# Attention scores with every head in its own group of 32 array rows

## What was changed

Every head now has 32 rows of its own: 24 for its parts, then two for the high and low part of the maximum, the rest of the eight multiply zeros. `key_pack` shrinks from 16 blocks to 4 and holds ones where no part is written; `query_pack` holds zeros there. A `scores` or `keyed` matmul contracts 32 rows, and two heads in neighbouring groups of rows are issued alternately into two banks, so both banks of a pair are filled together. The scores of a group are now eight matmuls of 256 columns instead of four of 512. The maximum is added to the queries by PE: an identity matmul copies `query_pack` into the bank and the two turned halves of the maximum are accumulated on it; ACT copies all 128 rows to `shifted_query`. The packing takes eight DMAs of 96 KB instead of one of 384 KB and four of 96 KB. The blocks of ones that ACT and DVE wrote at the start are gone, and the fetched expert rows get buffers of their own.

```diff
-PACKS = 1 + GH
+PACKS = 2 * GH
+QUAD = 32
...
-        key_pack = [sb(f"key_pack{p}", [P, HEADS, SEQ], F32R) for p in range(2)]
+        key_pack = [sb(f"key_pack{p}", [P, GROUPS, SEQ], F32R) for p in range(2)]
+        shifted_query = [sb(f"shifted_query{p}", [P, SEQ], F32R) for p in range(2)]
         v_ext = [sb(f"v_ext{p}", [P, TB, HEADS, VW]) for p in range(2)]
         row_max = [sb(f"row_max{p}", [P, TB, GH]) for p in range(2)]
-        max_parts = sb("max_parts", [P, TB, P])
+        max_parts = sb("max_parts", [P, TB, P], F32R)
...
-        got_space = key_pack[0][:].bitcast(F32).rearrange("p h t -> p (h t)")
-        got = [got_space[:, n * ROW:(n + 1) * ROW] for n in range(GOT)]
+        got = [sb(f"got{n}", [P, ROW])[:] for n in range(GOT)]
...
-                sp.dma_start(query_pack[p][0:GH * PR, :, :].bitcast(F32),
-                             spill[p][0].rearrange("(g j e) c t -> (j e c) g t", g=GROUPS, j=GH)).then_inc(packed[p], 16)
                 for j in range(GH):
-                    sp.dma_start(key_pack[p][PR * j:PR * j + PR, :, :].bitcast(F32).rearrange("r (g j) t -> r g j t", j=GH)[:, :, j, :],
-                                 spill[p][1].rearrange("(g j e) c t -> j (e c) g t", j=GH, g=GROUPS)[j]).then_inc(packed[p], 16)
-
-            sp.wait_ge(keys_zeroed[0], 1)
-            sp.wait_ge(keys_ones[0], 2)
+                    for n, tile in enumerate((query_pack[p], key_pack[p])):
+                        sp.dma_start(tile[QUAD * j:QUAD * j + PR, :, :].bitcast(F32),
+                                     spill[p][n].rearrange("(g j e) c t -> j (e c) g t", g=GROUPS, j=GH)[j]).then_inc(packed[p], 16)
+
+            sp.wait_ge(packs_set[0], 2)
             pack(Body(-1, True))
             load_x(slice(2 * FIRST_TILES, TILES), loaded_x)
-            sp.wait_ge(keys_zeroed[1], 1)
-            sp.wait_ge(keys_ones[1], 1)
+            sp.wait_ge(packs_set[1], 2)
...
-            pool.memset(key_pack[0][0:96, :, :].bitcast(F32), 0.0).then_inc(keys_zeroed[0], 1)
-            pool.memset(key_pack[1][0:96, :, :].bitcast(F32), 0.0).then_inc(keys_zeroed[1], 1)
+            for p in range(2):
+                pool.memset(key_pack[p][:].bitcast(F32), 1.0).then_inc(packs_set[p], 1)
+                pool.memset(query_pack[p][:].bitcast(F32), 0.0).then_inc(packs_set[p], 1)
...
+            def rows_of(j):
+                return slice(QUAD * j, QUAD * j + QUAD)
+
+            def scores(body, g, pair):
 
                 group = body.i * GROUPS + g
-                qt, pair = u // 2, u % 2
-                if g == 0 and u == 0:
+                if g == 0 and pair == 0:
                     pe.wait_ge(packed[body.p], (body.half(0) + 1) * 16 * PACKS)
-                at_least(pe, scores_drained, group * 4 + u - 1)
-                h = GH * g + 2 * pair
-                pe.matmul(score_bank[u % 2][:, :], query_pack[body.p][0:96, g, qt * P:(qt + 1) * P],
-                          key_pack[body.p][0:96, h:h + 2, :], start=True, stop=True).then_inc(scores_filled, 1)
-
-            def turn_max(body, name, group):
-
+                at_least(pe, scores_drained, group * GH + 2 * pair)
+                for qt in range(TB):
+                    for j in (2 * pair, 2 * pair + 1):
+                        last = pe.matmul(score_bank[j % 2][:, qt * SEQ:(qt + 1) * SEQ],
+                                         query_pack[body.p][rows_of(j), g, qt * P:(qt + 1) * P],
+                                         key_pack[body.p][rows_of(j), g, :], start=True, stop=True)
+                        if qt == TB - 1:
+                            last.then_inc(scores_filled, 1)
+
+            def turn_max(body, name, g):
+
+                group = body.i * GROUPS + g - 1
+                p, gg = (body.p, g - 1) if g else (1 - body.p, GROUPS - 1)
                 pe.wait_ge(max_lo, group + 1)
                 at_least(pe, turn_drained, body.before(name))
-                for t in range(TB):
-                    last = pe.transpose(turn_bank[:, t * P:(t + 1) * P], max_parts[:, t, :], ident[:])
+                pe.matmul(turn_bank[:, 0:SEQ], ident_r[:], query_pack[p][:, gg, :], start=True, stop=False)
+                for t in range(TB):
+                    last = pe.matmul(turn_bank[:, t * P:(t + 1) * P], max_parts[:, t, :], ident_r[:],
+                                     start=False, stop=t == TB - 1)
                 last.then_inc(turn_filled, 1)
 
-            def keyed(body, g, j, m_name):
+            def keyed(body, g, pair, m_name):
 
                 group = body.i * GROUPS + g - 1
                 p, gg = (body.p, g - 1) if g else (1 - body.p, GROUPS - 1)
-                if j == 0:
+                if pair == 0:
                     pe.wait_ge(turn_drained, body.after(m_name))
-                at_least(pe, exp_done, group * GH + j - 1)
+                at_least(pe, exp_done, group * GH + 2 * pair)
                 for kt in range(TB):
-                    last = pe.matmul(exp_bank[j % 2][:, kt * SEQ:(kt + 1) * SEQ],
-                                     key_pack[p][:, GH * gg + j, kt * P:(kt + 1) * P], query_pack[p][:, gg, :],
-                                     start=True, stop=True)
-                last.then_inc(keyed_filled, 1)
+                    for j in (2 * pair, 2 * pair + 1):
+                        last = pe.matmul(exp_bank[j % 2][:, kt * SEQ:(kt + 1) * SEQ],
+                                         key_pack[p][rows_of(j), gg, kt * P:(kt + 1) * P],
+                                         shifted_query[gg % 2][rows_of(j), :], start=True, stop=True)
+                        if kt == TB - 1:
+                            last.then_inc(keyed_filled, 1)
...
-                    if body.core and g == 0:
-                        scores(body, g, 1)
                     if g == 3 and body.prev:
                         project_out(body)
                     if has_m:
-                        turn_max(body, m_name, body.i * GROUPS + g - 1)
+                        turn_max(body, m_name, g)
                     if g == 2 and body.project:
                         project_v(body)
                     if has_u:
                         values(body, g)
                     if body.core:
-                        scores(body, g, 2)
+                        scores(body, g, 1)
                     if has_m:
                         keyed(body, g, 0, m_name)
                     if g == 0 and body.gate:
                         turn_tokens(body)
-                    if body.core:
-                        scores(body, g, 3)
-                    if has_m:
-                        keyed(body, g, 1, m_name)
                     if g == 0:
                         if body.project:
                             turn_normed(body)
@@ -821,16 +822,12 @@
                         mix(body)
                     if g == 2 and body.prev:
                         turn_context(body)
-                    if has_m:
-                        keyed(body, g, 2, m_name)
+                    if has_u:
+                        turn_values(body, u_name, g)
                     if body.core and g + 1 < GROUPS:
                         scores(body, g + 1, 0)
-                    if has_u:
-                        turn_values(body, u_name, g)
                     if has_m:
-                        keyed(body, g, 3, m_name)
-                    if body.core and g + 1 < GROUPS:
-                        scores(body, g + 1, 1)
+                        keyed(body, g, 1, m_name)
...
-            def key_ones(p, heads):
-
-                for h in heads:
-                    last = a.activation(key_pack[p][96:P, h, :], zeros[96:P, :], ACT.Identity, bias=head_rows[96:P, h % GH:h % GH + 1])
-                last.then_inc(keys_ones[p], 1)
-
-            a.wait_ge(pool_consts, 5)
             a.wait_ge(setup_vec, 1)
-            key_ones(0, range(HEADS // 2))
...
-            key_ones(1, range(HEADS))
 
             def place_max(body, g, name):
-                p, gg = (body.p, g - 1) if g else (1 - body.p, GROUPS - 1)
                 a.wait_ge(turn_filled, body.after(name))
-                a.activation(query_pack[p][96:P, gg, :], turn_bank[96:P, 0:SEQ], ACT.Copy).then_inc(turn_drained, 1)
+                a.activation(shifted_query[(g - 1) % 2][:], turn_bank[:, 0:SEQ], ACT.Copy).then_inc(turn_drained, 1)
...
-            for h in range(HEADS // 2, HEADS):
-                last = v.tensor_scalar(key_pack[0][96:P, h, :], zeros[96:P, :], head_rows[96:P, h % GH:h % GH + 1], None, ALU.add)
-            last.then_inc(keys_ones[0], 1)
...
-            def reduce_scores(body, g, u):
+            def reduce_scores(body, g, j):
                 group = body.i * GROUPS + g
-                qt, pair = u // 2, u % 2
-                v.wait_ge(scores_filled, group * 4 + u + 1)
-                v.reduce_max(row_max[g % 2][:, qt, 2 * pair:2 * pair + 2], score_bank[u % 2][:, :].rearrange("p (h k) -> p h k", h=2),
+                v.wait_ge(scores_filled, group * GH + j + 1)
```

(45 more changed lines are left out.)

## What the kernel has to compute

```
q, k, v = split(x @ w_qkv + b_qkv, 3)            # 16 heads of 8
scores  = einsum('bqhd,bkhd->bhqk', q, k) / sqrt(8)
probs   = softmax(scores, axis=-1)
ctx     = einsum('bhqk,bkhd->bqhd', probs, v)
out     = ctx @ w_o + b_o
```

## The kernel as it stood

| | |
|---|---|
| three runs | 649.81 us median (647.97 to 654.6) |
| span of the profiled execution | 648.9 us |
| PE busy | 518.1 us, 80% |
| PE weight loads busy | 371.1 us, 57% |
| DVE busy | 464.1 us, 72% |
| ACT busy | 366.0 us, 56% |
| POOL busy | 262.2 us, 40% |
| bodies | from about 37 us to about 415 us |
| expert loop and end | the rest |

### Its profile

One profiled execution on the slowest core, in us unless ns is written; L12 is line 12 of the kernel. 1 busy time (PEld: TensorE's weight loads), 2 busy tenths in 40 slices (PEclk: granted clock), 3 DMA queues, 4 the chain that ended last, 5 costly groups with the idle time before them and its releaser, 6 DMA issues.

```text
span 648.9 us, 15488 instructions
## 1 busy us (share of the span) xinstructions
PE 518.1 (80%) x3679; PEld 371.1 (57%) x3680; DVE 464.1 (72%) x1524; ACT 366.0 (56%) x843; POOL 262.2 (40%) x386
## 2 busy tenths in 40 slices
PE   4266688998988899898989889519999999999700
PEld 2243556665766666566656656306767777677600
DVE  7446378889889988988988868446666666666556
ACT  3454557776776667677776757304444444444427
POOL 9200022454255235525533452522444454454551
PEclk9999689999999999999999989859999999999955
DMA  4277533124214312431232540021111111111094
GB/s 102 82 234 229 160 98 103 62 67 114 86 35 109 105 58 63 113 94 49 84 109 69 178 114 14 22 66 52 54 52 55 53 55 51 52 54 57 30 271 122
DMA packets 61906, 58.06 MB, mean 89 GB/s; under 512 B 7376, under 2 KB 56144, under 8 KB 61616
## 3 DMA queue, kind: packets, MB, share of 16 engines
q1 hardware_dynamic: 54384, 41.19, 23.3%
q0 software_dynamic: 4544, 9.39, 4.1%
q10 hardware_dynamic: 2944, 7.08, 3.4%
HBM read 33.04 MB, written 24.59 MB: 89 GB/s over the span
## 4 chain that ended last, share of the span: by engine, by line
PE 51%; DVE 18%; ACT 9%; issue 8%; DMA 6%; DVEq 3%; POOL 2%; ACTq 2%; SPq 1%; POOLq 0%
PE bank L859 8%; PE bank L872 7%; PE bank L729 7%; PE bank L696 7%; PE bank L715 5%; DVE row_max L1184 4%; ACT probs L981 4%; PE bank L865 4%; PE bank L667 3%; DVE max_parts L1200 2%; DMA key_pack<-spill 2%; PE bank L704 2%; ACTq L998 2%; DVE stats L1114 2%; DVEq L1416 2%
## 5 line engine op out<-in xcount | busy, mean ns | idle before, releaser
L1184 DVE TENSOR_REDUCE row_max<-bank 128x2 f32<-128x512 f32 x256 | 170.3, 683 | 51.6 <-PE bank L696 50.4
L981 ACT ACTIVATE probs<-bank 128x512 f32<-128x512 f32 x256 | 147.4, 600 | 17.3 <-PE bank L715 12.9
L696 PE MATMUL bank<-key_pack,query_pack 96*128 96x512 f32 x256 | 112.3, 451 | 28.0 <-DMA key_pack<-spill 14.3
L715 PE MATMUL bank<-query_pack,key_pack 128*128 128x256 f32 x512 | 115.1, 311 | 14.2 <-ACT query_pack L967 10.6
L614 POOL DMA_INDIRECT result_dram<-probs,goes_to x71 | 69.2, 975 | 98.6 <-DVE probs L1428 94.6
L583 POOL DMA_INDIRECT sorted_dram<-rows,place_i x64 | 64.2, 1003 | 108.1 <-DVE rows L1277 93.5
L715 PEld LDWEIGHTS bank<-query_pack,key_pack 128*128 128x128 f32 x512 | 88.6, 192 | 31.6 <-ACT probs L981 12.4
L1049 ACT ACTIVATE act<-up 128x512 f32<-128x512 f32 x71 | 44.7, 630 | 103.1 <-DVE up L1419 103.1
L1419 DVE TENSOR_TENSOR up<-bank,xt_all 128x512 f32<-128x512 f32 x71 | 49.1, 692 | 48.3 <-PE bank L859 45.7
L696 PEld LDWEIGHTS bank<-key_pack,query_pack 96*128 96x128 f32 x256 | 48.2, 193 | 61.7 <-DVE row_max L1184 36.7
L859 PE MATMUL bank<-w_sb,got_t 128*128 x142 | 76.7, 623 | 2.7 <-DVE got_t L1413 1.8
(11 more groups left out here) (160 smaller groups left out, 856.6 us busy)
## 6 DMA issues: line engine op xcount, KB each, us to landing
spill<-qk_hi SPq DMA_DIRECT2D x32, 256.0 KB, 2.3
query_pack<-spill SPq DMA_DIRECT2D x16, 384.0 KB
key_pack<-spill SPq DMA_DIRECT2D x64, 96.0 KB
key_pack<-sorted_dram SPq DMA_DIRECT2D x71, 65.0 KB, 1.8
spill<-qk_lo SPq DMA_DIRECT2D x32, 128.0 KB, 2.0
w_sb<-w_dram ACTq DMA_DIRECT2D x1, 2048.0 KB, 9.3
xt_all<-b_dram ACTq DMA_DIRECT2D x1, 2048.0 KB, 7.5
probs<-result_dram SPq DMA_DIRECT2D x8, 256.0 KB, 4.3
```

Of the source, the lines that this page charges most:

```text
L696: pe.matmul(score_bank[u % 2][:, :], query_pack[body.p][0:96, g, qt * P:(qt + 1) * P], key_pack[body.p][0:96, h:h + 2, :], start=True, sto ...
L715: last = pe.matmul(exp_bank[j % 2][:, kt * SEQ:(kt + 1) * SEQ], key_pack[p][:, GH * gg + j, kt * P:(kt + 1) * P], query_pack[p][:, gg, :], ...
L981: a.activation(probs[:, GH * ((g + 1) % 2) + j, :, :], exp_bank[j % 2][:, :], ACT.Exp, scale=SCALE).then_inc(exp_done, 1)
L1184: v.reduce_max(row_max[g % 2][:, qt, 2 * pair:2 * pair + 2], score_bank[u % 2][:, :].rearrange("p (h k) -> p h k", h=2), AX.X).then_inc(sc ...
```

## A guess before measuring

DVE's busy 19.4 us a body was taken to stay; with waiting a body takes 21.5 us instead of 22.3, saving 13 us over 16, and the start saves 5: 649.8 - 13 - 5 = 632 us, range 612 to 658.

## Measured

New time over old: 1.113, so slower.

The change made the kernel slower: 723.5 us (720.4 to 724.7, four runs) against 649.1 us, a ratio of 1.113 with a 95% interval of 1.110 to 1.117. The span of the profiled execution grew from 648.9 to 722.2 us, and TensorE's mean granted clock over it fell from 0.944 to 0.777.

What follows compares the result with a forecast made beforehand.

Steps and rivals of the forecast that it cites:

- Two heads side by side: Scores and keyed matmuls on PE: heads in different row groups overlap, so a group's sixteen take 2.1 us, not 3.5.
- DVE's time and the wait in each group: Attention body: DVE's busy 19.4 us stay; it waits some 0.6 us between reductions, hidden in one or two of four groups.
- the sum of 21.5 us: Forecast length of an attention body, DVE's busy time plus its waiting, against 22.3 us before; 13 us saved over 16 bodies.
- The start: Kernel start: DVE's `key_pack` fills, holding the chain for 8.0 us, go; counted as 5 us saved.
- The way to the other side: Attention groups: weight loads or tile-shape switches keep row groups apart, giving 678 us; slower by over 1% had chance 0.20.
- the lost double buffering: Score banks filled in pairs, in the slower case: adds 0.3 us a group, part of 33 us for 64 groups.

## Looking back

### Why the prediction was wrong

The prediction was 632 us with a range of 612 to 658 us and 0.68 for faster; measured were 723.5 us. The change is slower for two reasons. It hands the banks over in pairs, which makes DVE and ACT wait for TensorE; that hand-over alone, waits and orders together, on the old matmuls and with the clock held at 1.00 by added matmuls of no use, costs 44.8 us (693.8 against 649.0 us). And TensorE's granted clock falls from 1.00 to 0.50 for half of each attention body, after stretches in which it has little to do (busy 1.56 of 3 us in one of them); with 30 matmuls of no use a body at those places the clock was back at 1.00 and the changed kernel took 699.8 instead of 723.5 us. Idle time is not the whole reason for the falls: with the old hand-over and the new 32-row matmuls the clock was 0.64 and the kernel took 758.6 us, and the kernel before, with nothing changed but the rows of its scores matmuls, 32 instead of 96, took 757.0 us. What exactly takes the clock down stays open.

**How the 74 us divide.** The clock takes at least the 23.7 us that came back. The added matmuls themselves stand on the chain with about 1.1 us a body, 18 us for 16 bodies, so an estimate is 42 us for the clock and the remaining 32 us for the hand-over less what the row groups saved. The split within the change is not settled better than that; in the kernel with the hand-over alone it is 26 and 45 us.

**Two heads side by side: right.** The prediction expected matmuls of two heads in different groups of rows to overlap, and counted 2.1 us for the sixteen scores and keyed matmuls of a group, against 3.5 us before. At the full clock (with the added matmuls) they took 0.125 us each, 2.0 us a group. The Trainium skill, "TensorEngine Tiling (Array Packing)", Key Properties, says that tiles operate independently, and the trace agrees. In these kernels that came only with the pairs: with one bank at a time they took 0.21 us each, 3.4 us a group. Over the whole changed kernel, at its lower clock, they took 0.163 us each (83.5 and 83.3 us for 1024), 2.6 us a group.

**DVE's time and the wait in each group: the step that failed first.** The prediction took DVE's busy 19.4 us a body as the floor (19.7 by the rows from 180 to 340 us) and added waiting between the second and third reduction of a group, 0.6 us in the two or three groups of a body where it isn't hidden. That makes 1.2 to 1.8 us; the sum of 21.5 us holds 2.1, which its own terms don't give. Both are too small. With the hand-over alone, at a clock of 1.00, a body took 25.2 us, though DVE was busy 18.2 us of it. Between 180 and 340 us DVE waited 25.3 us for the scores (8.8 before), about 4.0 us a body instead of 1.2. The other half was not priced at all: the two banks of the exponentials are handed over in pairs too, and ACT waited 27.5 us for them there (3.6 before). The third and fourth group of a body hang on DVE and ACT, so a wait there is on the path. The prediction also put its waiting in the place of the 2.9 us a body in which DVE was already idle, as if TensorE had caused all of that. Added to it, the same terms give 19.4 + 2.9 + 2.1 = 24.4 us.

**The clock: left out.** Every duration in the sum was read at a clock of 1.00, and the prediction did not ask whether it would stay there. After the change TensorE was busy 131 of 160 us at a mean clock of 0.76, against 144 of 160 at 1.00. The stretches in which TensorE was busy all the time came right after its idle time and ran at half speed (250 to 253 and 259 to 262 us): what was saved in one part of the body was paid back in the other. The Trainium skill, "TensorE: Matmul & The Clock Gate", section "What's actually happening", says that the throttled state is the default and activity releases it. The traces agree, in that added work without any use brought the clock back.

**The start: right in kind.** That the fills of ones at the start go was taken as 5 us. The first reduction starts at 34.23 instead of 37.75 us, 3.5 us earlier.

**The way to the other side.** The prediction saw 678 us if the row groups did not run side by side. The kernel came out slower although they did. That way also put the lost double buffering at 0.3 us a group, 1.2 us a body; with the hand-over alone and the clock at 1.00 a body was 2.7 us longer (25.2 against 22.5).

### What to carry to other kernels

When a change takes work off TensorE while another engine sets the pace, look at the granted clock in stretches of a few microseconds, and price the parts where TensorE is the bound at half speed as well: here TensorE was busy 131 of 160 us at 0.76 where it had been busy 144 at 1.00. Two banks that are filled together only after both are drained act as one buffer; the gain from tiles side by side has to be larger than the wait of the engines that drain them, and it was not here. To tell a loss of clock from a loss of waiting, add matmuls of no use in TensorE's gaps and see which part of the time comes back. Put them where it waits: 22 spread evenly made the kernel slower, 773.2 us. And look at how much of the chain they take themselves.

### What the runs showed of the hardware

- Cutting the contraction of four matmuls a group from 96 to 32 rows, with nothing else changed, took the kernel from 649.7 to 757.0 us. The clock was 0.50 for bodies in which TensorE was busy all the time, and it fell after 3 us with TensorE busy 2.82; with 96 rows it had stayed at 1.00 while busy 90%, and after 3 us with 1.94 busy too. What TensorE runs matters to the clock, not only how long it is busy. Whether that is the number of rows, or the switches between tile shapes that come with it, is not shown.
- The same kernel was slower even where its clock was 1.00: 24.4 us a body instead of 22.5. With 32 rows, 105 to 175 us, and with 96 rows, 120 to 180 us:

```profile
L715 PE MATMUL bank<-query_pack,key_pack 128*128 128x256 f32 x93 | 22.9, 332 | 0.5 <-ACT probs L981 0.5
L696 PE MATMUL bank<-key_pack,query_pack 32*128 32x512 f32 x44 | 21.2, 490 | 2.0 <-DVE row_max L1184 2.0
```

```profile
L715 PE MATMUL bank<-query_pack,key_pack 128*128 128x256 f32 x84 | 18.9, 310 | 0.4 <-ACT probs L981 0.4
L696 PE MATMUL bank<-key_pack,query_pack 96*128 96x512 f32 x42 | 17.9, 434 | 1.8 <-DVE row_max L1184 1.6
```

  A scores matmul took 0.482 us of busy time (21.2 us for 44) against 0.426 (17.9 for 42), and a keyed one, which was not changed, 0.246 against 0.225; that makes 1.6 us a body. The Trainium skill, "TensorEngine Tiling (Array Packing)", Key Properties, says that changing the tiling mode drains the engine. These numbers agree with that; no run shows the drain itself.
- Bodies fell on the same lengths in kernels with different work: about 27.3 us in the change, in the hand-over alone and in two of the kernels with added matmuls, and about 30.7 us in two others. In each of these the clock fell at the same places of every body or every second one. Why just these lengths was not tried.
